# A third products buffer in freed load slots, and loads of one tile each

### What does this kernel compute?

```python
F, D = (32, 64)
x = inputs.reshape(-1, F, D)                    # 2048 x 32 x 64, float32
xt = jnp.transpose(x, (0, 2, 1))
had = jnp.einsum('bhd,bmd->bhmd', xt, xt)
had = had.reshape(B, F, D, D)                   # 64 x 64 x 32 cut anew into 32 matrices of 64 x 64
iu, ju = jnp.triu_indices(D, k=1)
V = had[:, :, iu, ju]
return V.reshape(B, -1)                         # 2048 x 64512
```

### Which lines change?

From unit 37 on (the first unit of tile 9) three buffers of eight fields are used in turn. The third is no new memory: it is the load slots of tiles 1 to 8, which have been read to the end by then. Tiles 9 to 15 have two load slots, used in turn. Tile 10 is loaded ahead of the store of unit 29 as before, tiles 11 to 15 each in a load of its own, ahead of the stores of units 41, 45, 49, 53 and 57, all in SyncE's queue.

```diff
--- before.py
+++ after.py
@@ -7,15 +7,18 @@
 MULT = mybir.AluOpType.mult
 
 P = 128
-SLOTS = 10
-BUFFERS = 2
+
+SLOTS = 2
+EARLY_SLOTS = 8
+BUFFERS = 3
 DOUBLED = 2
 GROUP = 8
 PAD = 8
 DOUBLED_PAD = 32
 FIRST_GROUPS = (2, 6, 8, 8, 8)
 
-LOADS = ((0, 1, None), (1, 4, None), (4, 7, None), (7, 10, None), (10, 11, 29), (11, 16, 29))
+LOADS = ((0, 1, None), (1, 4, None), (4, 7, None), (7, 10, None),
+         (10, 11, 29), (11, 12, 41), (12, 13, 45), (13, 14, 49), (14, 15, 53), (15, 16, 57))
 
 
 def interleaved(*runs):
@@ -67,21 +70,34 @@
     def load_of(t):
         return next(n for n, (t0, t1, _) in enumerate(LOADS) if t0 <= t < t1)
 
-    def slot_of(t):
-
-        return (t - 1) % SLOTS
+    def slot_at(t):
+
+        if 0 < t <= EARLY_SLOTS:
+            return (t - 1) * STRIDE
+        return EARLY_SLOTS * STRIDE + (t + 1) % SLOTS * (STRIDE + PAD)
+
+
+    THREE = first_unit(EARLY_SLOTS + 1)
+    ALL = EARLY_SLOTS * STRIDE + SLOTS * (STRIDE + PAD)
+    buffer_of = [c % 2 if c < THREE else (2, THREE % 2, 1 - THREE % 2)[(c - THREE) % 3] for c in range(first_unit(TILES))]
+
+    def stores_of(b, c):
+
+        return buffer_of[:c].count(b)
 
     x_tiles = x_dram.rearrange("(p t) f two d -> p (t f two d)", p=P)
     out_tiles = out_dram.rearrange("(p t) n -> t p n", p=P)
 
     with ExitStack() as ctx:
 
-        even_odd = ctx.enter_context(nc.sbuf_tensor("even_odd", [P, SLOTS * STRIDE + PAD], F32))
+
+        even_odd = ctx.enter_context(nc.sbuf_tensor("even_odd", [P, ALL], F32))
 
         even_twice = ctx.enter_context(nc.psum_tensor("even_twice", [P, DOUBLED, DOUBLED_STRIDE], F32))
         warm = ctx.enter_context(nc.sbuf_tensor("warm", [P, PAD], F32))
         products = [ctx.enter_context(nc.sbuf_tensor(f"products{b}", [P, GROUP * PAIRS], F32))
-                    for b in range(BUFFERS)]
+                    for b in range(BUFFERS - 1)] + [even_odd]
+        assert GROUP * PAIRS <= EARLY_SLOTS * STRIDE
 
         sbuf_pads_set = ctx.enter_context(nc.semaphore("sbuf_pads_set"))
         psum_pads_set = ctx.enter_context(nc.semaphore("psum_pads_set"))
@@ -99,14 +115,14 @@
 
         def load(queue, n):
             t0, t1, _ = LOADS[n]
-            at = slot_of(t0) * STRIDE
+            at = slot_at(t0)
             queue.dma_start(even_odd[:, at:at + (t1 - t0) * STRIDE],
                             x_tiles[:, t0 * STRIDE:t1 * STRIDE]).then_inc(x_loaded[n], 16)
 
         @block.scalar
         def _(act):
             def double(t):
-                at = slot_of(t) * STRIDE
+                at = slot_at(t)
                 fields = even_odd[:, at:at + STRIDE].rearrange("p (f two d) -> p f two d", two=2, d=D)
                 even = fields[:, :, 0, :]
                 twice = even_twice[:, t % DOUBLED, 0:F * W].rearrange("p (f w) -> p f w", w=W)
@@ -117,8 +133,8 @@
                 if before is None:
                     load(act, n)
 
-            act.wait_ge(sbuf_pads_set, 1)
-            nc.scalar.copy(warm[:, :], even_odd[:, SLOTS * STRIDE:SLOTS * STRIDE + PAD]).then_inc(act_warm, 1)
+            act.wait_ge(sbuf_pads_set, SLOTS)
+            nc.scalar.copy(warm[:, :], even_odd[:, ALL - PAD:ALL]).then_inc(act_warm, 1)
 
             act.wait_ge(psum_pads_set, DOUBLED)
             for t in range(TILES):
@@ -130,11 +146,11 @@
         @block.vector
         def _(dve):
             def multiply(t, fields, buffer, i, m):
-                k, slot = fields[1] - fields[0], slot_of(t)
+                k = fields[1] - fields[0]
                 first = bass.AP(even_twice, (t % DOUBLED) * DOUBLED_STRIDE + fields[0] * W + i,
                                 [[DOUBLED * DOUBLED_STRIDE, P], [W, k], [1, m], [1, ROWS - i]])
-                second = bass.AP(even_odd, slot * STRIDE + i * H + i + 1,
-                                 [[SLOTS * STRIDE + PAD, P], [0, k], [H + 1, m], [1, ROWS - i]])
+                second = bass.AP(even_odd, slot_at(t) + i * H + i + 1,
+                                 [[ALL, P], [0, k], [H + 1, m], [1, ROWS - i]])
                 return nc.vector.tensor_tensor(place(buffer, k, i, m), first, second, MULT)
 
             for s in range(DOUBLED):
@@ -145,39 +161,51 @@
                     c = first_unit(t) + n
                     if n == 0:
                         dve.wait_ge(even_doubled, 2 * (t + 1))
-                    if c >= BUFFERS:
-                        dve.wait_ge(unit_stored[c % BUFFERS], 16 * (c // BUFFERS))
+                    b = buffer_of[c]
+                    if stores_of(b, c):
+                        dve.wait_ge(unit_stored[b], 16 * stores_of(b, c))
+                    elif b == 2:
+
+                        dve.wait_ge(upper_computed, len(upper) * c)
+                        dve.wait_ge(lower_computed, len(lower) * c)
                     for i, m, follows in upper:
                         if follows is not None:
                             dve.wait_ge(upper_computed, len(upper) * c + follows + 1)
-                        multiply(t, fields, c % BUFFERS, i, m).then_inc(upper_computed, 1)
+                        multiply(t, fields, b, i, m).then_inc(upper_computed, 1)
 
         @block.gpsimd
         def _(pool):
             def multiply(t, fields, buffer, i, m):
-                k, r, at = fields[1] - fields[0], i - D, slot_of(t) * STRIDE + D
+                k, r, at = fields[1] - fields[0], i - D, slot_at(t) + D
                 first = bass.AP(even_odd, at + fields[0] * H + r + 1,
-                                [[SLOTS * STRIDE + PAD, P], [H, k], [1, m], [1, ROWS - i]])
+                                [[ALL, P], [H, k], [1, m], [1, ROWS - i]])
                 second = bass.AP(even_odd, at + r * H + r + 1,
-                                 [[SLOTS * STRIDE + PAD, P], [0, k], [H + 1, m], [1, ROWS - i]])
+                                 [[ALL, P], [0, k], [H + 1, m], [1, ROWS - i]])
                 return nc.gpsimd.tensor_tensor(place(buffer, k, i, m), first, second, MULT)
 
-            nc.gpsimd.memset(even_odd[:, SLOTS * STRIDE:SLOTS * STRIDE + PAD], 0.0).then_inc(sbuf_pads_set, 1)
-            pool.wait_ge(sbuf_pads_set, 1)
+            for n in range(SLOTS):
+                end = ALL - n * (STRIDE + PAD)
+                nc.gpsimd.memset(even_odd[:, end - PAD:end], 0.0).then_inc(sbuf_pads_set, 1)
+            pool.wait_ge(sbuf_pads_set, SLOTS)
             for t in range(TILES):
                 for n, fields in enumerate(first_plan if t == 0 else plan):
                     c = first_unit(t) + n
                     if n == 0:
                         pool.wait_ge(x_loaded[load_of(t)], 16)
-                        if t % SLOTS and t + 1 < TILES:
+                        if 0 < t <= EARLY_SLOTS:
 
                             pool.wait_ge(x_loaded[load_of(t + 1)], 16)
-                    if c >= BUFFERS:
-                        pool.wait_ge(unit_stored[c % BUFFERS], 16 * (c // BUFFERS))
+                    b = buffer_of[c]
+                    if stores_of(b, c):
+                        pool.wait_ge(unit_stored[b], 16 * stores_of(b, c))
+                    elif b == 2:
+
+                        pool.wait_ge(upper_computed, len(upper) * c)
+                        pool.wait_ge(lower_computed, len(lower) * c)
                     for i, m, follows in lower:
                         if follows is not None:
                             pool.wait_ge(lower_computed, len(lower) * c + follows + 1)
-                        multiply(t, fields, c % BUFFERS, i, m).then_inc(lower_computed, 1)
+                        multiply(t, fields, b, i, m).then_inc(lower_computed, 1)
 
         @block.sync
         def _(sp):
@@ -189,18 +217,19 @@
             for t in range(TILES):
                 for n, fields in enumerate(first_plan if t == 0 else plan):
                     c = first_unit(t) + n
-                    for u, (_, t1, before) in enumerate(LOADS):
+                    for u, (t0, _, before) in enumerate(LOADS):
                         if c == before:
 
-                            sp.wait_ge(upper_computed, len(upper) * first_unit(t1 - SLOTS))
-                            sp.wait_ge(lower_computed, len(lower) * first_unit(t1 - SLOTS))
+                            had = t0 - SLOTS if t0 > EARLY_SLOTS + SLOTS else 0
+                            sp.wait_ge(upper_computed, len(upper) * first_unit(had + 1))
+                            sp.wait_ge(lower_computed, len(lower) * first_unit(had + 1))
                             load(sp, u)
                     sp.wait_ge(upper_computed, len(upper) * (c + 1))
                     sp.wait_ge(lower_computed, len(lower) * (c + 1))
-                    store(t, fields, c % BUFFERS)
+                    store(t, fields, buffer_of[c])
             total = first_unit(TILES)
             for b in range(BUFFERS):
-                sp.wait_ge(unit_stored[b], 16 * len(range(b, total, BUFFERS)))
+                sp.wait_ge(unit_stored[b], 16 * stores_of(b, total))
 
 
 def kernel(r_inputs):
```

### Where does the old version spend its time?

How to read it: one execution, slowest core, us unless ns; L and a number is a source line. 1 busy time by engine, 2 the same in 40 slices (tenths; PEclk the granted TensorE clock), 3 DMA queues, 4 the chain that set the end, 5 groups by cost and what they waited for, 6 DMA issues and landing times.

```text
span 1269.1 us, 2463 instructions
## 1 busy us (share of the span) xinstructions
DVE 895.8 (71%) x1107; ACT 32.4 (3%) x34; POOL 730.5 (58%) x1110
## 2 busy tenths in 40 slices
DVE  5776776776876866863776776776876866866862
ACT  1000000000000000000000000000000000000000
POOL 5665665665665665652565565665665665655651
DMA  9999999999999999999999999999999999999998
GB/s 407 436 431 423 449 428 425 449 427 425 450 425 425 451 423 431 447 413 430 429 425 445 429 425 423 453 423 425 444 433 423 427 449 425 427 425 449 423 427 362
DMA packets 10243, 545.42 MB, mean 430 GB/s; under 512 B 1136, under 2 KB 1136, under 8 KB 1136
## 3 DMA queue, kind: packets, MB, share of 16 engines
q1 hardware_dynamic: 9648, 534.78, 97.6%
q10 hardware_dynamic: 576, 10.49, 2.0%
HBM read 16.78 MB, written 528.48 MB: 430 GB/s over the span
## 4 chain that ended last, share of the span: by engine, by line
DMA 62%; DVE 36%; ACT 0%; issue 0%; DVEq 0%; ACTq 0%
DMA out_dram<-products 62%; DVE products L138 36%; DMA even_odd<-x_dram 0%; ACT even_twice L113 0%; ACT even_twice L114 0%; DVEq L77 0%; DVEq L147 0%; ACTq L125 0%
## 5 line engine op out<-in xcount | busy, mean ns | idle before, releaser
L138 DVE TENSOR_TENSOR products<-even_twice,even_odd 128x976 f32<-128x976 f32 (+18 forms) x1105 | 895.7, 886 | 347.9 <-DMA out_dram<-products 341.1
L163 POOL TENSOR_TENSOR products<-even_odd 128x112 f32<-128x112 f32 (+17 forms) x1105 | 730.1, 704 | 511.0 <-DMA out_dram<-products 506.0
L113 ACT COPY even_twice<-even_odd 128x992 f32<-128x992 f32 x16 | 15.8, 989 | 1058.3 <-DVE products L138 1051.4
L114 ACT COPY even_twice<-even_odd 128x1024 f32<-128x1024 f32 x16 | 16.1, 1009 | 0.0
L121 ACT ACT_TABLE_LOAD x1 | 1.3, 1283 | 2.7 <-issue 2.7
L141 DVE MEMSET even_twice<- 128x32 f32 x2 | 0.1, 85 | 0.8 <-PEq L215 0.8
L165 POOL MEMSET even_odd<- 128x8 f32 x1 | 0.1, 104 | 0.3 <-POOLq L215 0.3
L215 POOL MEMSET const-float32-0.0<- 128x1 f32 x1 | 0.1, 98 | 0.2 <-issue 0.2
L121 ACT COPY warm<-even_odd 128x8 f32<-128x8 f32 x1 | 0.2, 197 | 0.0
L215 POOL MEMSET const-bfloat16-1.0<- 128x1 bf16 x1 | 0.1, 101 | 0.0
L215 POOL MEMSET const-uint8-127<- 128x1 uint8 x1 | 0.1, 101 | 0.0
## 6 DMA issues: line engine op xcount, KB each, us to landing
out_dram<-products SPq DMA_DIRECT2D x63, 8064.0 KB, 24.2
even_odd<-x_dram ACTq DMA_DIRECT2D x3, 3072.0 KB, 22.3
out_dram<-products SPq DMA_DIRECT2D x1, 6048.0 KB, 24.7
even_odd<-x_dram SPq DMA_DIRECT2D x1, 5120.0 KB, 38.2
out_dram<-products SPq DMA_DIRECT2D x1, 2016.0 KB, 16.2
even_odd<-x_dram ACTq DMA_DIRECT2D x1, 1024.0 KB, 4.9
even_odd<-x_dram SPq DMA_DIRECT2D x1, 1024.0 KB, 26.3
```

The costliest lines, as they stand in the source:

```text
L113: nc.scalar.copy(twice[:, :, 0:D - 1], even[:, :, 1:D]).then_inc(even_doubled, 1)
L114: nc.scalar.copy(twice[:, :, D - 1:W], even).then_inc(even_doubled, 1)
L138: return nc.vector.tensor_tensor(place(buffer, k, i, m), first, second, MULT)
L163: return nc.gpsimd.tensor_tensor(place(buffer, k, i, m), first, second, MULT)
```

### How long did it take before?

| what | value |
|---|---|
| time, median of three runs | 1271.02 us |
| time of the profiled execution | 1270.89 us |
| its span | 1269.1 us |
| VectorE (DVE) busy | 895.8 us, 71% |
| GpSimd (POOL) busy | 730.5 us, 58% |
| ScalarE (ACT) busy | 32.4 us, 3% |
| HBM traffic over the span | 430 GB/s |
| VectorE's idle time that ended with a store's landing | 341.1 us |

### What happened to the run time?

Run time stayed within half a per cent, up by 0.40%.

| | before | after |
|---|---|---|
| time, median of six runs | 1271.01 us | 1276.11 us (1275.61 to 1276.36) |
| ratio to before | | 1.0040, 95% interval 1.0030 to 1.0051 |
| span of the profiled execution | 1269.1 us | 1274.0 us |
| VectorE busy | 895.8 us | 895.7 us |

The account below looks back on a forecast made before the run. The DMA store queue, not the engines, was taken to bound the kernel. 1271.0 us before, plus 0 for the third buffer, plus 1.5 for the added turns, gave 1272.5 us, range 1269.5 to 1276.5.

Parts of the forecast that it names:

- What bounds the kernel: Whole kernel: the DMA store queue bounds it, not the engines; one store queue takes 97.6% of the time of 16 engines.
- The third buffer is worth nothing: Stores from unit 37 on: a third buffer only lets stores stand longer in the queue, 0 us.
- The rival, an idle moment at the handover: Between stores from unit 37: deeper queue closes hidden idle time, 0.15 us a store, 1267.7 us; faster by over 0.2%: chance 0.1.
- The price of a turn: Store queue turning to loads and back, six times instead of once: taken as 1.5 us in all.
- its bound: Five more turns at a fixed price, from the 563.79 to 598.27 us interval: 0.78 us each, 3.9 us in all.
- the other reading: Loads among the stores: reads are merely slower per byte, so five more turns cost nothing.

### Why was the prediction right in its direction and short in its size?

**What bounds the kernel (right).** The forecast said that the one queue of stores bounds the kernel and that VectorE's waits are only its shadow. VectorE's busy time stayed at 895.7 us, and a plain store takes 19.14 us from landing to landing before and after.

**The third buffer is worth nothing (right).** It was put at 0 us. With the five added turns kept and the third buffer undone, the kernel took 1276.43 us, against 1276.11 with it. With it stores land 46 us after issue instead of 24.2; the queue was never short of work. No run has the third buffer in a kernel whose loads stand together in one turn, so its worth is shown only beside the five separate loads.

**The rival, an idle moment at the handover (it exists, and off the path).** The prediction's other side was an idle time in the DMA engines that a share of 1.00 hides and a deeper queue closes, 0.15 us a store over some 32 stores (units 37 to 64 are 28), for 1267.7 us. In the sorted landing times of the 16 DMA engines, 15 do most stores in about 19.01 us and the last in 19.13 to 19.17; two of the 15 now and then fall behind by 0.5 to 0.8 us at once. With two buffers the fast ones gain a little on each store until the spread is 3.9 us; then they too land every 19.14 us, held by the buffers. With three buffers they run on at 19.01, and the spread reaches 9.9 us: counted from the start of the span, the first engine is done 1.1 us earlier than before, the last 4.9 us later. A deeper queue takes idle time from the fast engines, and the slowest one, which had none, ends the kernel.

**The price of a turn (the term that was too small).** Main cause of the measured outcome: the change makes the store queue turn to a load and back six times instead of once, and the time grew by 5.1 us, about 1 us for each of five added turns, with no byte added. By the times from landing to landing in the profiled executions, 4.9 us apart, 4.0 of it lie at the five new turns (16.47 us over plain stores, less five loads at 2.49) and 0.85 at the turn that both kernels have, which lost more with one load in it than with six. It is shown from several sides. All six tiles loaded one by one, but in a single turn: 1270.84 us, nothing lost. Three turns in the kernel before: 1273.64 us. The five separate loads with two buffers: 1276.43 us. Eleven turns with the same bytes: 1279.37 us. The prediction had this mechanism and its bound, 0.78 us a turn or 3.9 us in all, from one interval of the trace of before. It then cut the term by more than half, to 1.5 us, as a value between that bound and the other reading, that reads are only slower per byte. No row called for this cut, and with it the sum came to 1272.5 us. So the likeliest outcome, within 0.2% (chance 0.6), did not come; slower by over 0.2% had 0.3. That the range reached to 1276.5 was luck: its top lay 0.4 us over the measured 1276.11, while the sum with the full 3.9 us is 1274.9, and nothing in the working leads higher. The other reading fell: one-tile loads back to back take 2.49 us each, near their share of the bytes at the stores' rate (6,144 KB in 14.57 us is 2.43 each).

**Even the bound was short.** It came from the one turn of the kernel before, with six tiles in a row. Over two intervals that turn is 15.28 us over two plain stores; at 2.49 us a load that leaves 0.34 for the turn. The same turn with one tile in it, in the kernel after, leaves 1.2 us (3.67 less 2.49). The one turn at hand was a cheap one, so its remainder was no upper bound for the short ones. And it was cheap only for the engines that land last, which VectorE's intervals follow: the median of the 16 landings lost 1.3 us at that same turn beyond 2.49 a load (19.81 and 34.48 us, against 19.02 for its plain store). Why the last engines lost less there isn't shown.

**What a turn does to the engines (seen, the reason not settled).** An 8,064 KB store is eight packets of 64,512 bytes on each engine, 2.38 us each; a one-tile load is eight of 8,192 bytes on each, 0.309 us when nothing disturbs them. Counted in the traces from about 549 us of the span on:

```
                                         time, us   long store packets   mean load packet,
                                                    (over 2.85 us)       8,192 B, us
before (one turn)                         1270.99         13                 0.327
six one-tile loads in one turn            1270.84         13                 0.320
five loads in the other queue             1272.86         16                 0.309 (the five)
three turns                               1273.64         36                 (other sizes)
the change (six turns)                    1276.11         36                 0.358
the five loads with two buffers           1276.43         64                 0.409
eleven turns                              1279.37         51                 (other sizes)
```

The long packets take mostly 3.0 to 3.5 us, about 0.8 more than others, and stand at turns: in the kernel before, 13 engines have one at 557.5 to 558.0 us, just ahead of the only turn. With three buffers the leading 12 engines have them at the turns of units 29 and 41 alone, and lose 0.2 us or less at each of the last four turns (by the median landing, beyond 2.49 us for the load). At the last three turns three or four late engines have them, 3.1 to 3.4 us, and these end the kernel; at the turn of unit 45, where no engine has one, the kernel lost 0.09 us. The count alone doesn't give the time: with two buffers nearly all engines have them, 64 in all, for the same loss. In the other queue they hardly occur. The Trainium skill ("DMA: Bandwidth & Descriptors", section "Queues, rings and completion order") says that each DMA engine takes the queues that have work in turn, a packet at a time. The traces agree: the packets of the loads in ScalarE's queue start 2.7 us apart, one packet of a store and one of the load, and those loads landed 25.9 us after issue in the median, while stores of SyncE's queue were under way; in SyncE's own queue they waited behind the stores, 46.3 us to landing. No run here shows why a store packet ahead of a load in the same queue lasts longer, nor why one of the five loads in the other queue still cost 0.9 us more than 2.49. What remains of the loss with the other queue, 1.8 us, fits the sum over plain stores: 3.61 us at the first of the six turns, which stayed in SyncE's queue, with 13.41 for the five loads, is 17.02, and 1.74 over the 15.28 of before.

### What carries over to other kernels?

Where one DMA queue of stores bounds a kernel, count how often the queue turns from stores to loads, not only the bytes: here each added turn made the kernel 0.8 to 1.3 us slower, little of it by the bytes, and small loads back to back cost nothing extra. If loads have to come among the stores, try them in another queue; that gave back 3.25 of 5.1 us. And take no upper bound of such a price from a single instance. A deeper ring of buffers brings nothing where the wait for a store is only the time until the queue has moved the bytes.

### What did the runs show of the hardware?

- A DMA share of 1.00 doesn't say that every DMA engine is full. The last engine of 16 needed 19.14 us for most stores, where the others did them in 19.01, 0.7% less, and it set the pace; the others idled until the third buffer let them run ahead. With the loads in the other queue they ran 7.8 us ahead, with six turns, which hit the late engines, 9.9, with eleven 13.8.
- The price of a turn isn't even over the engines: from the start of the span, the mean of the 16 last landings moved by only 0.5 us with the change (1265.3 to 1265.8), the last one by 4.9 (1268.7 to 1273.5). A part of this is the idle time that the third buffer took from the leading engines: with two buffers and the same six turns the mean moved by 6.1 us (to 1271.4).
- One-tile loads in ScalarE's queue landed 25.9 us after issue in the median and left the stores almost undisturbed, though each engine took packets of loads and stores by turns. So most of the price is not one of a DMA engine's going from a store's packet to a load's. The Trainium skill ("DMA: Bandwidth & Descriptors", section "Issuing engines are not separate DMA queues") says that starting DMAs from several engines saves only the time of starting them. The measurement differs: here it saved 3.25 us of the DMA engines' own time.
